# Recurrent weights of a gated recurrence as two scaled fp16 parts instead of three bf16 parts

## The diff under test

The weights are scaled by a power of two taken from their largest magnitude (found on VectorE at the start, with two small matmuls to carry it across partitions), and split into two fp16 parts. The coarse h is multiplied by two parts, the fine h by one. The x weights and the bias are scaled alike, and ScalarE's tanh undoes the factor through its scale, now a register instead of a constant. The fp32 copy and the fine part of r*h are made in one operation each for both halves, after both coarse parts. The order of the last four fine candidate matmuls goes from k outermost to m outermost.

```diff
-        wpart = [sb(f"wpart{i}", [P, K2, 4, D], BF16) for i in range(3)]
+        wpart = [sb(f"wpart{i}", [P, K2, 4, D], FP16) for i in range(2)]
...
-            def part(s, gt, m, k, src, which, parts=None):
-                for w in parts or range(3 if which == HI else 2):
+            def part(s, gt, m, k, src, which):
+                for w in range(2 if which == HI else 1):
...
                 if not after_p:
-                    part(s, GATE_Z, 0, 0, hi, HI, (0, 1))
+                    for m, k in ((0, 0), (0, 1), (1, 0)):
+                        part(s, GATE_Z, m, k, hi, HI)
                 pe.wait_ge(pl_ok if after_p else hl_ok, q if after_p else t1_)
...
-                for k in range(K2):
-                    pe.wait_ge(rhl_ok, t2 + 1 + k)
-                    for m in range(2):
+                pe.wait_ge(rhl_ok, t1_ + 1)
+                for m in range(2):
+                    for k in range(K2):
                         l = part(s, GATE_H, m, k, rh_lo, LO)
-                        if k == 1:
-                            l.then_inc(h_ps, 1)
+                    l.then_inc(h_ps, 1)
...
+            pe.wait_ge(mag_ok, 1)
+            mm(F[0][0:1, 0:P], wmagp[:, 0:1], ident32[:, :], start=True).then_inc(mag_ps, 1)
+            pe.wait_ge(pow2_ok, 3)
+            mm(F[0][:, P:P + 1], ones32[0:1, :], pow2[0:1, 0:1].bitcast(FP32), start=True).then_inc(pow2_ps, 1)
             pe.wait_ge(x_in[0], 16)
             for i in range(12):
+                if i % 4 == 0:
+                    pe.wait_ge(wx_scaled, i // 4 + 1)
                 fill_x(0, i, start=i in (0, 2, 8))
...
-                        act.activation(tr[:, m, :], ps_gate(s, GATE_R, m), ACT.Tanh, scale=0.5).then_inc(tr_ok, 1)
+                        act.activation(tr[:, m, :], ps_gate(s, GATE_R, m), ACT.Tanh,
+                                       scale=half_reg).then_inc(tr_ok, 1)
...
+            for gt in range(4):
+                dve.wait_ge(ld_wh[gt], 16)
+                l = dve.tensor_reduce(wmag[:, gt:gt + 1], wh32[:, :, gt, :], AX.XY, ALU.max, apply_absolute_value=True)
...
+            for gt in (GATE_R, GATE_H, GATE_Z):
+                dve.tensor_scalar(wx32[:, :, gt, :], wx32[:, :, gt, :], scl[:, 0:1], None, ALU.mult).then_inc(wx_scaled, 1)
+            dve.tensor_scalar(bpart[:, :, :], bpart[:, :, :], scl[:, 0:1], None, ALU.mult).then_inc(bias_ok, 1)
+            for k in range(K2):
+                dve.tensor_scalar(wh32[:, k], wh32[:, k], scl[:, 0:1], None, ALU.mult).then_inc(wh_scaled, 1)
...
                     for m in range(2):
                         dve.wait_ge(tr_ok, t2_ + m + 1)
                         dve.scalar_tensor_tensor(rh_hi[:, m, :], tr[:, m, :], 1.0, h_half[:, m, :], ALU.add,
                                                  ALU.mult).then_inc(rhh_ok, 1)
-                        dve.scalar_tensor_tensor(rh32[:, m, :], tr[:, m, :], 1.0, h_half[:, m, :], ALU.add,
-                                                 ALU.mult).then_inc(rh32_ok, 1)
-                    for m in range(2):
-                        dve.wait_ge(rh32_ok, rh_counts[m])
-                        dve.tensor_tensor(rh_lo[:, m, :], rh32[:, m, :], rh_hi[:, m, :], ALU.subtract).then_inc(rhl_ok, 1)
+                    dve.scalar_tensor_tensor(rh32[:, :, :], tr[:, :, :], 1.0, h_half[:, :, :], ALU.add,
+                                             ALU.mult).then_inc(rh32_ok, 1)
+                    dve.wait_ge(rh32_ok, rh_count[0])
+                    dve.tensor_tensor(rh_lo[:, :, :], rh32[:, :, :], rh_hi[:, :, :], ALU.subtract).then_inc(rhl_ok, 1)
```

More of the change, by code:

```diff
@@ L62, in build_program @@
         wh32 = sb("wh32", [P, K2, 4, D])
-        wpart = [sb(f"wpart{i}", [P, K2, 4, D], BF16) for i in range(3)]
+        wpart = [sb(f"wpart{i}", [P, K2, 4, D], FP16) for i in range(2)]
+        wmag = sb("wmag", [P, 4])
+        wmagp = sb("wmagp", [P, 1])
+        mag1 = sb("mag1", [1, 1])
+        expo = sb("expo", [1, 1], INT32)
+        pow2 = sb("pow2", [1, 3], INT32)
+        scl = sb("scl", [P, 1])
         brow = sb("brow", [1, 4, D])
@@ L145, in build_program @@
         sstage = [hm[:, s, 1, :].rearrange("p (k n) -> p k n", k=K2) for s in range(2)]
-        wrem = [yn[:, s, :, :] for s in range(2)]
         lstage = [g[0:R, s, 0, :].rearrange("p (w n) -> p w n", w=2) for s in range(2)]
@@ L186, in build_program @@
         ld = {n: sem("ld_" + n) for n in
-              ("wh", "wx", "y", "b", "w1", "w2", "b1", "mlpc", "cw", "q0", "q1", "row")}
+              ("wx", "y", "b", "w1", "w2", "b1", "mlpc", "cw", "q0", "q1", "row")}
+        ld_wh = [sem(f"ld_wh{g}") for g in range(4)]
+        mag_ok, mag_ps = sem("mag_ok"), sem("mag_ps")
+        pow2_ok, pow2_ps = sem("pow2_ok"), sem("pow2_ps")
+        wx_scaled, wh_scaled = sem("wx_scaled"), sem("wh_scaled")
         con = sem("con")
@@ L243, in _ @@
                 src = Wg[gt] if gt == GATE_P else Wg[gt][D:2 * D, :]
-                sp.dma_start(wh32[:, :, gt, :], src.rearrange("(k p) n -> p k n", p=P)).then_inc(ld["wh"], 16)
+                sp.dma_start(wh32[:, :, gt, :], src.rearrange("(k p) n -> p k n", p=P)).then_inc(ld_wh[gt], 16)
             sp.dma_start(wstage[0].rearrange("p (k n) -> p k n", k=K2), w1T.rearrange("(k p) n -> p k n", p=P)).then_inc(ld["w1"], 16)
@@ L567, in step @@
                     gate32(s, GATE_Z, 1, src).then_inc(z_ps, 1)
-                    pe.wait_ge(rh32_ok, t2 + 2)
+                    pe.wait_ge(rh32_ok, t1_ + 1)
                     for m in range(2):
@@ L587, in step @@
                     l.then_inc(r_ps, 1)
-                part(s, GATE_Z, 0, 0, hi, HI, None if after_p else (2,))
-                part(s, GATE_Z, 0, 1, hi, HI)
-                for k in range(K2):
-                    part(s, GATE_Z, 1, k, hi, HI)
+                for m, k in ((0, 0), (0, 1), (1, 0), (1, 1)) if after_p else ((1, 1),):
+                    part(s, GATE_Z, m, k, hi, HI)
                 for m in range(2):
@@ L670, in iteration @@
                     if peeled and s == EXACT_STEPS:
-                        pe.wait_ge(parts_ok, 1)
+                        pe.wait_ge(parts_ok, 2)
                     step(j, s, exact)
@@ L697, in iteration @@
                             ffn_after_p(n, slot)
-            pe.wait_ge(ld["wx"], 16 * 3)
+            pe.wait_ge(con, 11)
+            pe.wait_ge(mag_ok, 1)
+            mm(F[0][0:1, 0:P], wmagp[:, 0:1], ident32[:, :], start=True).then_inc(mag_ps, 1)
+            pe.wait_ge(pow2_ok, 3)
+            mm(F[0][:, P:P + 1], ones32[0:1, :], pow2[0:1, 0:1].bitcast(FP32), start=True).then_inc(pow2_ps, 1)
             pe.wait_ge(x_in[0], 16)
             for i in range(12):
+                if i % 4 == 0:
+                    pe.wait_ge(wx_scaled, i // 4 + 1)
                 fill_x(0, i, start=i in (0, 2, 8))
-            pe.wait_ge(con, 11)
             pe.wait_ge(bias_ok, 1)
@@ L707, in _ @@
                 fill_bias(0, which, start=False)
-            pe.wait_ge(ld["wh"], 16 * 4)
+            pe.wait_ge(wh_scaled, 2)
             pe.wait_ge(ld["y"], 16)
@@ L846, in _ @@
         def _(act):
+            half_reg, inv_reg = act.alloc_register("half_inv_scale"), act.alloc_register("inv_scale")
             GELU = [(7, 0), (7, 1), (8, 0), (9, 0)]
@@ L900, in iteration @@
                         act.wait_ge(r_ps, t2_ + m + 1)
-                        act.activation(tr[:, m, :], ps_gate(s, GATE_R, m), ACT.Tanh, scale=0.5).then_inc(tr_ok, 1)
+                        act.activation(tr[:, m, :], ps_gate(s, GATE_R, m), ACT.Tanh,
+                                       scale=half_reg).then_inc(tr_ok, 1)
                     act.wait_ge(z_ps, t1_ + 1)
-                    act.activation(tz[:, :, :], ps_z(s), ACT.Tanh, scale=0.5).then_inc(tz_ok, 1)
+                    act.activation(tz[:, :, :], ps_z(s), ACT.Tanh, scale=half_reg).then_inc(tz_ok, 1)
                     if with_ffn:
@@ L909, in iteration @@
                         act.wait_ge(h_ps, t2_ + m + 1)
-                        act.activation(cand[:, m, :], ps_gate(s, GATE_H, m), ACT.Tanh).then_inc(cand_ok, 1)
+                        act.activation(cand[:, m, :], ps_gate(s, GATE_H, m), ACT.Tanh,
+                                       scale=inv_reg).then_inc(cand_ok, 1)
                     if s % CHUNK == CHUNK - 1:
                         act.wait_ge(p_ps, q + 1)
-                        act.activation(hp_hi[:, :, :], ps_p(s), ACT.Tanh).then_inc(php_ok, 1)
-                        act.activation(hp32[:, :, :], ps_p(s), ACT.Tanh).then_inc(p32_ok, 1)
+                        act.activation(hp_hi[:, :, :], ps_p(s), ACT.Tanh, scale=inv_reg).then_inc(php_ok, 1)
+                        act.activation(hp32[:, :, :], ps_p(s), ACT.Tanh, scale=inv_reg).then_inc(p32_ok, 1)
                         act.wait_ge(p32_ok, q + 1)
@@ L923, in iteration @@
                         init_piece(s, 1)
+            act.wait_ge(pow2_ok, 3)
+            act.reg_load(half_reg, pow2[0:1, 2:3])
```

(41 more changed lines are left out.)

## What the kernel has to compute

```python
def step(h, inp):
    x_t, prop = inp
    comb = jnp.concatenate([x_t, h], axis=-1)
    z = jax.nn.sigmoid(comb @ Wz + bz)
    r = jax.nn.sigmoid(comb @ Wr + br)
    comb2 = jnp.concatenate([x_t, r * h], axis=-1)
    h_cand = jnp.tanh(comb2 @ Wh + bh)
    h_new = (1.0 - z) * h + z * h_cand
    h_next = jnp.where(prop, jnp.tanh(h_new @ Wp + bp), h_new)   # every 4th step
    return (h_next, h_new)
_, ys = jax.lax.scan(step, h0, (xs, do_prop))
...
def bitlinear(x, w, b):          # the FFN: bitlinear, gelu, bitlinear
    xn = rmsnorm(x)
    xq = xn + jax.lax.stop_gradient(activation_quant(xn) - xn)
    wq = w + jax.lax.stop_gradient(weight_quant(w) - w)
    return jnp.einsum('bsi,oi->bso', xq, wq) + b
```

## The kernel as it stood

| quantity | value |
|---|---|
| time, median of 3 launches | 1790.64 us (1790.49 to 1792.66) |
| profiled execution: its span | 1789.5 us |
| instructions in the span | 91717 |
| TensorE matmul busy | 1670.9 us (93%), 36268 matmuls |
| TensorE weight load busy | 1408.2 us (79%) |
| VectorE / ScalarE / GpSimd busy | 1064.7 / 785.2 / 240.3 us |
| chain that ended last, by engine | PE 76%, issue 10%, DVE 4%, POOLq 4%, ACT 3%, POOL 3% |
| TensorE busy from 600 to 1200 us | 565.63 us, granted clock 0.50 |
| granted clock from 1560 us on | 1.00 |
| first matmul of the x part / of the recurrence | 7.78 / 13.73 us |

### Its profile

One profiled execution on the slowest core, in us unless ns is written; L12 is line 12 of the kernel. 1 busy time (PEld: TensorE's weight loads), 2 busy tenths in 40 slices (PEclk: granted clock), 3 DMA queues, 4 the chain that ended last, 5 costly groups with the idle time before them and its releaser, 6 DMA issues.

```text
span 1789.5 us, 91717 instructions
## 1 busy us (share of the span) xinstructions
PE 1670.9 (93%) x36268; PEld 1408.2 (79%) x36268; DVE 1064.7 (59%) x7566; ACT 785.2 (44%) x4289; POOL 240.3 (13%) x647
## 2 busy tenths in 40 slices
PE   7899989898989898989898989898989899799998
PEld 7778878787878787878787878787878787576775
DVE  6677656566666666656566656666666666122222
ACT  2244444444444444444444444444444444334433
POOL 2211111111101011111111111111111111111111
PEclk6555555555555555555555555555555555899999
DMA  4200000000000000000000000000000001010100
GB/s 142 64 7 13 13 14 13 14 13 14 13 14 13 14 13 14 13 14 13 14 13 14 13 13 14 8 13 11 16 11 13 14 13 37 25 48 0 48 24 24
DMA packets 33590, 36.36 MB, mean 20 GB/s; under 512 B 3250, under 2 KB 30646, under 8 KB 33079
## 3 DMA queue, kind: packets, MB, share of 16 engines
q1 hardware_dynamic: 33078, 29.53, 5.3%
HBM read 21.13 MB, written 8.39 MB: 16 GB/s over the span
## 4 chain that ended last, share of the span: by engine, by line
PE 76%; issue 10%; DVE 4%; POOLq 4%; ACT 3%; POOL 3%; DMA 0%; SPq 0%; DVEq 0%; ACTq 0%
PE bank L424 72%; ACT u_t L872 2%; PE bank L802 1%; POOLq L398 1%; DVE zc L1192 1%; POOL st L402 1%; PE bank L493 1%; PE bank L461 1%; DVE f_mx L1123 1%; POOLq L400 1%; ACT tz L903 1%; POOL st L389 1%; DVE h_hi L1196 1%; POOLq L403 1%; PE bank L469 0%
## 5 line engine op out<-in xcount | busy, mean ns | idle before, releaser
L424 PEld LDWEIGHTS bank<-h_hi,wpart 128*128 128x128 bf16 x10668 | 355.8, 105 | 150.8 <-DVE h_hi L1196 138.0
L424 PE MATMUL bank<-h_hi,wpart 128*128 128x8 f16 x10668 | 421.4, 169 | 17.1 <-DVE h_hi L1196 13.4
L424 PE MATMUL bank<-h_lo,wpart 128*128 128x8 f16 x7112 | 317.9, 168 | 0.4 <-DVE h_lo L1201 0.4
L1169 DVE SCALAR_TENSOR_TENSOR rh_hi<-tr,h_half 128x8 f16<-128x8 f32 x1024 | 167.2, 167 | 253.6 <-ACT tr L901 245.6
L424 PE MATMUL bank<-x_blk,wx 128*128 128x128 f32 x792 | 278.5, 458 | 7.8 <-DMA wx<-in_Wh 7.8
L424 PEld LDWEIGHTS bank<-h_lo,wpart 128*128 128x128 bf16 x7112 | 258.3, 104 | 0.5 <-DVE h_lo L1201 0.5
L424 PE MATMUL bank<-rh_hi,wpart 128*128 128x8 f16 x6096 | 248.9, 170 | 2.4 <-DVE rh_hi L1169 2.0
L901 ACT ACTIVATE tr<-bank 128x8 f32<-128x8 f32 x1024 | 146.6, 178 | 157.2 <-PE bank L424 152.7
L424 PEld LDWEIGHTS bank<-x_blk,wx 128*128 128x128 f32 x792 | 202.7, 318 | 14.3 <-DMA wx<-in_Wh 7.8
L424 PEld LDWEIGHTS bank<-rh_hi,wpart 128*128 128x128 bf16 x6096 | 207.5, 105 | 4.2 <-DVE rh_hi L1169 3.2
L1192 DVE SCALAR_TENSOR_TENSOR zc<-tz,cand 128x8 f32<-128x8 f32 x1024 | 126.6, 165 | 132.7 <-ACT cand L910 121.8
(11 more groups left out here) (150 smaller groups left out, 2297.2 us busy)
## 6 DMA issues: line engine op xcount, KB each, us to landing
x_blk<-in_xT SPq DMA_DIRECT2D x33, 128.0 KB, 2.2
xt<-in_xrows SPq DMA_DIRECT2D x32, 128.0 KB, 2.0
mixed<-xo SPq DMA_DIRECT2D x32, 128.0 KB, 1.8
out<-result SPq DMA_DIRECT2D x8, 512.0 KB, 2.9
x<-mixed SPq DMA_DIRECT2D x12, 256.0 KB, 4.4
hm<-in_qT SPq DMA_DIRECT2D x6, 256.0 KB
hm<-in_scT SPq DMA_DIRECT2D x12, 128.0 KB
x<-in_w1T SPq DMA_DIRECT2D x1, 1024.0 KB, 7.4
```

The lines of the kernel that those rows point to most:

```text
L424: return pe.matmul(o, l, r, start=start, stop=True, skip_group_check=True)
L1169: dve.scalar_tensor_tensor(rh_hi[:, m, :], tr[:, m, :], 1.0, h_half[:, m, :], ALU.add, ALU.mult).then_inc(rhh_ok, 1)
```

## A guess before measuring

The recurrence, with TensorE following a chain through ScalarE and VectorE, was taken to bound the time. The terms summed as 1790.6 - 94 + 23 + 4 - 7 = 1717 us; predicted 1715 us, range 1678 to 1748 us.

## Measured

The kernel now needs 1.7% less time.

The changed kernel takes 1760.39 us (median of 4, 1758.17 to 1763.18) against 1791.3 us for the kernel before in the same comparison: ratio 0.9829, 95% interval 0.9815 to 0.9842. It is faster by 1.7%, some 30 us, where 1715 us was forecast. That is clear of the spread of the launches, but less than the 2% from which a change is called faster here. The profiled execution spans 1761.4 us.

What follows compares the result with a forecast made beforehand.

Steps and rivals of the forecast that it cites:

- recurrence: Chain of steps through TensorE, ScalarE and VectorE: 0.74 us saved per four steps, 94 us in all.
- "issue" stalls: TensorE's instruction supply: fewer instructions may shorten these stalls, counted loosely as 7 us saved.
- the gain of the candidate: First half of the candidate needs 2 fine matmuls instead of 7, so its tanh comes about 0.15 us sooner per step.
- GpSimd wait: ScalarE's quantising pass waits for GpSimd's statistics, whose stretch can't shrink: 0.44 us per block, with slot 3, 23 us back.
- start and end: Magnitude and scaling before the x part cost about 7 us, the lighter split returns 3: 4 us added.
- most of TensorE's relief lies off the chain: Of some 350 us of TensorE matmuls removed, most is not on the chain; rh_lo becomes a new wait.
- the wait in slot 3: Part of the GpSimd term: a wait in slot 3 taking some 0.3 us, within the 23 us given back.
- The way to the other side: Tanh with register scale takes 0.1 us longer on 2.25 waits per step, 115 us, giving 1832 us; slower 0.04.

## Afterwards

### Why the prediction was wrong

The forecast was 1715 us: 94 us from the recurrence, 23 us given back to GpSimd, 4 us for the start, 7 us from shorter "issue" stalls. The time was 1760.39 us, 30 us under the kernel before. Why so little came of 13,204 matmuls removed: most of them were not on the chain, the fine part of r*h, which VectorE makes, took over as the limit of a step (without that wait the kernel took 1687.68 us), and the loop's jump back became dearer by a third of what the steps gained. Two steps of the forecast failed: the gain of the candidate, counted too large by 29 us, and the "issue" stalls, taken to shrink by 7 us where they grew by 20 us. The terms, in us, from the lengths of the steps in both traces:

| term | forecast | measured | how measured |
|---|---|---|---|
| recurrence | -94 | -65 | (3 x 0.09 + 0.24) x 128 |
| GpSimd wait | +23 | +12 | slots 11 and 12 together +0.05 instead of -0.33, in 31 blocks |
| start and end | +4 | +7 | step 3 written 5.5 us later, the end after the last step 1.4 us longer |
| "issue" stalls | -7 | +20 | slot 0 with the jump less slot 0 without: 5.03 to 6.46 us, 14 times |

They sum to -26 us; the spans differ by 28 us, and the slots not listed give most of the rest.

**That most of TensorE's relief lies off the chain: right.** I said that the fine matmuls of gate r would start no sooner, since 14 coarse ones still stand before them, and they start 0.37 us into the step against 0.38 us; h_lo was ready at 0.31 us. I said that those of the candidate would be held by VectorE instead of TensorE, and they start at 1.45 us, before at 1.44 us. When they were let go without the fine part of r*h, the kernel took 1687.68 us, 73 us less, of which some 7 us are shorter jumps back; the rest is what the new wait costs.

**The size of the candidate term: wrong.** I said that the candidate's tanh would come 0.15 us sooner and the step end as much sooner. It came 0.10 us sooner, at 1.71 us instead of 1.81 us, and the step gained 0.09 us. The 0.15 us comes out as 0.01 us, by which the fine part was put sooner (1.43 us against 1.44 us), and five matmuls of 0.027 us, since I let the first half need two fine matmuls instead of seven. Both are off: the fine matmuls start at 1.45 us, and the kernel before, with k outermost, needed six up to the end of the first half (two for each of three tiles). Four matmuls less are 0.11 us, and 0.01 us later leaves the 0.10 us measured. With 0.06 us less per step than forecast, and 0.01 us more behind a propagation, 512 steps make the 29 us between 94 and 65 us. The merging was no part of the loss: with the two operations split again the kernel took 1786.2 us, 26 us more, 20 of them in the steps.

**The "issue" stalls: wrong in sign.** I said that fewer TensorE instructions might shorten them, with no row behind it. What decides is where the loop head lies. After a jump back TensorE stands 3.5 to 4.3 us in these two kernels for the first block of instructions, and the next comes 2.8 to 3.5 us after it restarts. The kernel before had 53 matmuls in what was left of the first block and then stood 1.58 us (median of the 14 jumps); in the changed kernel the head had moved to where 10 were left, and it stood 2.94 us. With the head moved so that the second stall goes, the first one has a median of 3.56 us in the kernel before and 3.61 us in the changed one, at 2200 and 1368 matmuls per iteration: the number did not matter. Twenty dummy matmuls before the loop removed the second stall and brought the changed kernel from 1760.39 to 1715.33 us; sixty of them brought the kernel before from 1790 to 1764.33 us. That 1715.33 us is also my forecast is chance: the forecast had no second stall removed in it. Freed of that stall on both sides, the change is worth 49 us, and without the 20 us of the moved head it would have been some 50 us too.

**GpSimd's wait: right in kind, too large.** The forecast let GpSimd's chain keep the end of its stretch in place. ScalarE's wait for it in slot 12 grew from 0.20 us to 0.66 to 0.78 us in the blocks of the loop, and with GpSimd's chain shortened by its reciprocal slot 12 fell from 3.81 to 3.21 us and the kernel to 1740.8 us. The 0.3 us per block that I added for the wait in slot 3 did not come: no wait for GpSimd over 0.12 us stands in slot 3, and that step gains 0.09 us or more like the others. It costs 12 us, not 23.

**The start: right in kind.** The first recurrent matmul is at 21.16 us, before at 13.73 us, 7.4 us later, about the 7 us that I counted; the lighter split gave back 1.9 us by step 3, not 3. In the other runs of the changed kernel step 3 is written at 42.2 to 45.2 us, so this term is known to some 2 us only. The rows of the changed kernel:

```profile
12.15 0.16 DVE L1022 TENSOR_REDUCE wmagp<-wmag 128x1 f32<-128x4 f32 x1
...
15.48 5.20 PEld L433 LDWEIGHTS bank<-x_blk,wx 128*128 128x128 f32 x24 [0.92 <-issue]
...
21.16 1.86 PEld L433 LDWEIGHTS bank<-y_feat,wh 128*128 128x128 f32 x16
```

**The way to the other side did not come.** I had priced a tanh whose scale is a register at up to 0.1 us more. That of gate r takes 174 ns on average with a register, 178 ns with a constant; that of the candidate 174 ns with either.

### What to carry to other kernels

When work is taken from the busiest engine, put the times at which its inputs are ready beside the times at which it reaches them, for every wait of the chain: where the two are close, as for h_lo and rh_lo here, the saving ends there, and the next gain lies in the engine that makes the input. In a kernel with a hardware loop, look at the "issue" waits behind the jump back before a change is judged: a change that only shifts the loop head can gain or lose tens of us, and dummy instructions ahead of the loop, in idle time, tell this share from the change's own. A wait that costs little today, like 0.20 us for GpSimd, keeps its end in place when everything ahead of it gets quicker, and takes the gain of its whole stretch.

### What the runs showed of the hardware

A jump back of TensorE's loop cost 3.3 to 4.3 us until the first weight load in six of the eight kernels, 14 jumps in each, and up to 5.4 us in the other two (the one with the split operations, and the one without the wait for the fine part). The next block of instructions came 2.8 to 3.5 us after that restart in three kernels that had 53, 10 and 56 matmuls to run in the meantime; in every kernel its transfer began 0.5 to 1.2 us after the restart and took 0.9 to 1.6 us. A block held 126 matmuls, each of which is a weight load and a multiplication. The Trainium skill, on its page "Advanced Engine Details and Errata", section "ISA Cache", says that a line of the instruction cache is 16 KB and holds 256 instructions; the trace agrees, since the instruction transfers on queue q8 are all of 16 KB (227 packets, 3.72 MB) and 126 matmuls are 252 instructions, with a few for waits and registers.
